# Weighted sum of a graph layer: VectorE scales the rows of two of the ten pairs of a turn

## What was changed

VectorE (`nc.vector`) takes over the products of pairs 4 and 9 of each turn; GpSimd keeps the other eight. VectorE issues such a product right behind the two additions of the same pair (and behind `choose`, which stands at both pairs), for the next turn. A second semaphore, `lent_ready`, counts the products of VectorE, and SyncE and TensorE wait on the one that belongs to the pair. For the first turn VectorE makes both products ahead of its first addition.

```diff
+    LENT_PAIRS = (PAIRS // 2 - 1, PAIRS - 1)
+    POOLS = [p for p in range(PAIRS) if p not in LENT_PAIRS]
...
+        def scaled_by(i, p):
+            if p in LENT_PAIRS:
+                return lent_ready, len(LENT_PAIRS) * i + LENT_PAIRS.index(p) + 1
+            return scaled_ready, len(POOLS) * i + POOLS.index(p) + 1
+
+        def scale(eng, i, p):
+            return eng.tensor_tensor(scaled[:, 2 * p:2 * p + 2, 0:D].rearrange("p s (h d) -> p s h d", d=HD),
+                                     rows_in[:, 2 * p:2 * p + 2, 0:D].rearrange("p s (h d) -> p s h d", d=HD),
+                                     weight[:, bass.ds((PAIRS * i + p) * 2 * HEADS, 2 * HEADS)].rearrange("p (s h) -> p s h", h=HEADS).unsqueeze(3).to_broadcast([P, 2, HEADS, HD]),
+                                     ALU.mult)
...
-                        sp.wait_ge(scaled_ready, PAIRS * i - PAIRS + p + 1)
+                        sp.wait_ge(*scaled_by(i - 1, p))
...
-                    for p in range(PAIRS):
+                    for p in POOLS:
                         pool.wait_ge(landed[p], 16 * i + 16)
                         pool.wait_ge(summed, SLOTS * i - SLOTS + 2 * p + 2)
                         pool.sem_inc(tick, 1)
-                        scale(i, p)
+                        scale(nc.gpsimd, i, p).then_inc(scaled_ready, 1)
...
-                            pe.wait_ge(scaled_ready, PAIRS * i + s // 2 + 1)
+                            pe.wait_ge(*scaled_by(i, s // 2))
...
+                for p in LENT_PAIRS:
+                    ve.wait_ge(landed[p], 16)
+                    scale(nc.vector, 0, p).then_inc(lent_ready, 1)
                 with ve.Fori(0, turns - 1) as i:
                     tiles = tiles_of(nc, nc.vector.engine, e, SLOTS * i, SLOTS)
                     for s in range(0, SLOTS, 2):
                         add_pair(SLOTS * i + s, s, tiles[s:s + 2])
                         if s % FOUR >= MINE - 1:
                             choose(i + 1, s // FOUR)
+                        if s // 2 in LENT_PAIRS:
+                            ve.wait_ge(landed[s // 2], 16 * i + 32)
+                            scale(nc.vector, i + 1, s // 2).then_inc(lent_ready, 1)
```

More of the change, by code:

```diff
@@ L1013, in aggregate_saved @@
         landed = [m.sem(f"landed{p}") for p in range(PAIRS)]
-        apart, pick_ready, chosen, scaled_ready, summed, added, joined, weighed, tick = (
-            m.sem(n) for n in ("apart", "pick_ready", "chosen", "scaled_ready", "summed", "added", "joined", "weighed", "tick"))
+        apart, pick_ready, chosen, scaled_ready, lent_ready, summed, added, joined, weighed, tick = (
+            m.sem(n) for n in ("apart", "pick_ready", "chosen", "scaled_ready", "lent_ready", "summed", "added", "joined", "weighed", "tick"))
         count_ps = m.ps("count_ps")
         sums = (acc, odd)
+        def scaled_by(i, p):
[7 more added lines that the diff above has]
+                                     ALU.mult)
         with nc.Block() as block:
@@ L1034, in _ @@
             def _(pool):
[L1035 to L1039, removed]
-                for p in range(PAIRS):
+                for p in POOLS:
                     pool.wait_ge(landed[p], 16)
-                    scale(0, p)
+                    scale(nc.gpsimd, 0, p).then_inc(scaled_ready, 1)
                 with pool.Fori(1, turns) as i:
-                    for p in range(PAIRS):
+                    for p in POOLS:
                         pool.wait_ge(landed[p], 16 * i + 16)
```

## The program it belongs to

```python
h = jnp.einsum('ni,hio->nho', x, W)          # 3125 nodes, 8 heads x 32
hd = h[dst]
...
e = jnp.exp(alpha - mx[src])
s = jax.ops.segment_sum(e, src, num_segments=n)
att = e / (s[src] + EPS)
out = jax.ops.segment_sum(att[..., None] * hd, src, num_segments=n)
```

## The kernel as it stood

| what | value |
|---|---|
| time, median of three | 3140.63 us |
| profiled execution | 3144.27 us, span 3142.5 us |
| GpSimd's products (L1036) | 220, mean 1.055 us, first start 2518.62 us, 1.0 us of waits for TensorE in all |
| window 2530 to 2580 us, busy | TensorE 45.06, VectorE 40.03, ScalarE 40.71, GpSimd 50.00 us; granted clock 1.00, DMA share 0.89 |
| VectorE's first addition | starts at 2522.34 us |
| loads of rows | the first 21 are issued in 14.41 us from 2515.83 us on; 3.1 us from issue to landing |
| VectorE in the turn from 2607.50 us on | two additions of a pair start 0.34 us apart; pair 1 starts 0.68 us behind pair 0 |

### One profiled run, no edit

One profiled execution on the slowest core, in us unless ns is written; L12 is line 12 of the kernel. 1 busy time (PEld: TensorE's weight loads), 2 busy tenths in 40 slices (PEclk: granted clock), 3 DMA queues, 4 the chain that ended last, 5 costly groups with the idle time before them and its releaser, 6 DMA issues. The chain is left out here.

```text
span 3142.5 us, 62583 instructions
## 1 busy us (share of the span) xinstructions
PE 2193.8 (70%) x15055; PEld 1809.8 (58%) x15056; DVE 1643.8 (52%) x4125; ACT 1443.4 (46%) x3570; POOL 1402.3 (45%) x1441
## 2 busy tenths in 40 slices
PE   4889744444454589999556776777766589949991
PEld 3756423333332479999445665666666467738991
DVE  8899722222222543333555555555555777883336
ACT  6789422222232343434364444444444488742335
POOL 0000365656565223333145555555555199825550
PEclk9999866666666789999777777777777699979995
DMA  2300154322222511111325555555555288672223
GB/s 98 129 11 22 55 164 133 113 78 85 80 85 82 121 52 35 37 37 36 108 89 167 158 158 164 161 164 161 162 160 158 42 279 269 210 256 94 70 68 134
DMA packets 182438, 367.94 MB, mean 117 GB/s; under 512 B 30426, under 2 KB 67716, under 8 KB 182126
## 3 DMA queue, kind: packets, MB, share of 16 engines
q1 hardware_dynamic: 118489, 208.65, 19.5%
q0 software_dynamic: 53760, 148.67, 18.0%
q10 hardware_dynamic: 10133, 9.97, 0.9%
HBM read 275.35 MB, written 91.83 MB: 117 GB/s over the span
## 5 line engine op out<-in xcount | busy, mean ns | idle before, releaser
L843 POOL DMA_INDIRECT scores_rows<-h_gnn,scores_index x440 | 425.1, 966 | 390.0 <-ACT scores_ends L2148 273.6
L937 PE MATMUL sum_ps<-weightsL_w 128*128 128x256 f32 x880 | 318.7, 526 | 372.2 <-issue 190.6
L843 POOL DMA_INDIRECT weightsL_w<-y_gnn,sum_index x440 | 418.9, 952 | 276.8 <-PEq L941 154.7
L937 PEld LDWEIGHTS sum_ps<-weightsL_w 128*128 128x128 f32 x880 | 220.8, 264 | 470.2 <-issue 430.0
L952 DVE TENSOR_TENSOR sums_acc<-sums_acc,sum_ps 128x256 f32 x440 | 185.1, 421 | 500.0 <-remote 312.3
L2090 PE MATMUL scores_diff_ps<-scores_minus,scores_node 128*128 128x128 bf16 x2640 | 359.0, 249 | 90.5 <-issue 89.7
L2090 PEld LDWEIGHTS scores_diff_ps<-scores_minus,scores_node 128*128 128x128 bf16 x2640 | 292.0, 124 | 148.9 <-issue 121.6
L907 ACT ACTIVATE weightsL_w<-all_count_f,all_slot_src 128x128 f32<-128x128 f32 x440 | 133.8, 388 | 491.4 <-PEq L941 443.8
L1546 PE MATMUL expertsL_hid_ps<-sums_acc,expertsL_w 128*128 128x128 f32 x2816 | 335.8, 276 | 4.5 <-DVE sums_acc L1617 2.8
L1597 ACT ACTIVATE sums_acc<-expertsL_hid_ps,expertsL_b 128x128 f32<-128x128 f32 x704 | 197.6, 372 | 300.0 <-PE expertsL_hid_ps L1546 260.9
L2155 ACT ACTIVATE scores_size<-scores_diff_ps 128x512 f32<-128x512 f32 x220 | 129.1, 587 | 439.0 <-remote 342.6
(11 more groups left out here) (438 smaller groups left out, 4352.0 us busy)
## 6 DMA issues: line engine op xcount, KB each, us to landing
saved_gnn<-scores_rows SPq DMA_DIRECT2D x220, 264.0 KB
sum_rows<-saved_gnn SPq DMA_DIRECT2D x220, 264.0 KB, 3.1
weightsL_w<-in_L_ffn_W SPq DMA_DIRECT2D x16, 1024.0 KB
weightsL_w<-in_L_ffn_w SPq DMA_DIRECT2D x32, 512.0 KB, 9.2
scores_lanes<-slot_lanes SPq DMA_DIRECT2D x44, 320.0 KB
sort_low_b<-low_lanes SPq DMA_DIRECT2D x32, 416.0 KB, 3.8
weightsL_w<-ys_L SPq DMA_DIRECT2D x6, 1280.0 KB, 11.4
weightsL_w<-y_gnn,sum_index POOLq DMA_INDIRECT x440
```

Of the source, the lines that this page charges most:

```text
L843: pool.indirect_dma_start(out=self.rows[s] if isinstance(self.rows, list) else self.rows[:, s, :], out_offset=None, in_=table[:, :], in_of ...
L937: last = nc.tensor.matmul(ps[s % banks][:, 0:D], pick[h][:, s % HALF, :], g.rows[s], start=True, stop=True)
```

## Timing with the edit

Change in run time: +1.2%.

The changed kernel takes 3178.14 us, against 3140.63 us before: the ratio of the times, from all runs of both kernels, is 1.0125, with a 95% interval of 1.0103 to 1.0146. By the medians it is slower by 37.5 us, and the time lies above the predicted range. The profiled execution has a span of 3174.6 us, 32.1 us more than before. From here on, "the stage" is the time from VectorE's first copy in it to its last addition over all sums; two lines of the source view of the changed kernel bound it.

What follows compares the result with a forecast made beforehand. The prediction took VectorE's pause plus a chain of matmuls and additions as the limit. It added 21 x 0.4 = 8.4 us and 1 to 2 us at the start, about 10 us: 3150.5 us, range 3143 to 3162.

Steps and rivals of the forecast that it cites:

- its account of the product behind pair 4: Middle of a turn: VectorE's 128x512 product takes about 0.7 us, if the broadcast costs nothing, and VectorE falls that much back.
- By pair 9 about 0.1 us is left: Pairs 4 to 9: VectorE's undisturbed pairs take about 0.68 us against TensorE's 0.9, leaving about 0.1 us of the delay.
- The product at the end of the turn: Behind pair 9, ahead of VectorE's pause: adds about 0.15 us if tile numbers are read meanwhile, otherwise 0.6 to 0.7 us.
- the cheap case: Behind pair 9: the sequencer reads the tile numbers while the product runs; only wait and address arithmetic add, about 0.15 us.
- sum of 0.4 us a turn: Whole turn: both products together add 0.4 us, taken between the two cases behind pair 9; 21 turns give 8.4 us.
- The start: First turn: VectorE waits for the tenth load, first addition about 3 us later, mostly won back; loss 1 to 2 us.
- The claim that relieving GpSimd brings nothing: Each turn: GpSimd is nearly always busy but not the limit; the 2 us removed from it are off the path.

## Review

### Why the prediction was wrong

The prediction was 3150.5 us, slower by about 10 us; the direction held, but the loss was 37.5 us, outside its range of 3143 to 3162 us. The step that failed is its account of the product behind pair 4: it priced the product at 0.7 us and let VectorE make up all but 0.1 us of it by pair 9. The product took 1.48 us, and 1.26 us were left at pair 9.

- **Main cause: VectorE's product behind pair 4 stands behind GpSimd's.** The prediction took 0.7 us for a product of 128x512 from two other instructions of VectorE, during which GpSimd had no product in flight. That is right for the product by itself (0.68 us) and wrong where it stands: in the middle of the turn it took 1.48 us, because GpSimd had started a product 0.12 us earlier and both read two operands from SBUF. With VectorE's product put 0.26 us earlier, ahead of the choice (the 0/1 matrix that VectorE makes), it started first and took 0.68 us; the turn fell from 11.79 to 10.99 us and the stage from 269.8 to 252.7 us. These 17.1 us are about half of the 35.4 us that the stage had lost. With the weight operand of VectorE's products in PSUM, the product took 0.68 us too, and so it did with GpSimd's products replaced by fillings that read nothing. In all three kernels the way from the first addition of pair 0 to that of pair 9 fell by the same 0.80 us. The Trainium skill, in "SBUF — State Buffer", section "Who interferes with whom", says that a VectorE instruction with two SBUF inputs contends with a GpSimd instruction that reads SBUF and not with one that only writes it, that the port pair they share is an exclusive lock, and that issue order decides who blocks. The traces agree: 1.48 us behind a reading GpSimd, 0.68 us with one input in PSUM, 0.68 us while GpSimd only wrote, and 0.68 us when VectorE came first.

- **"By pair 9 about 0.1 us is left" failed even without the collision.** The prediction let VectorE make up the product in the middle of the turn, as its pairs can follow each other in 0.68 us against about 0.9 us of TensorE. With the product ahead of the choice, and so without the collision, the first addition of pair 5 came 0.60 us later than before (4.92 against 4.32 us behind that of pair 0) and that of pair 9 still 0.46 us later (8.28 against 7.82 us). Only 0.14 us were made up. The reason is read from the records and has no run of its own: with five banks TensorE soon stands too. It waited 0.22 us for the first addition of pair 5, and VectorE cannot add what TensorE has not yet made. No run had more banks.

- **The product at the end of the turn lay mostly hidden.** The prediction put 0.15 us on it if the tile numbers are read while it runs, and 0.6 to 0.7 us if not. From pair 9 to the next turn the changed kernel took 2.71 us against 2.53, that is 0.18 us more; with pair 9 alone on VectorE it was 0.31 us. So the cheap case was nearly true. The prediction's sum of 0.4 us a turn became 1.44 us: 0.80 of collision and 0.46 of the product's own length in the middle, 0.18 at the end.

- **The start was under-sized.** Forecast was a first addition 3 us later, of which the first turn wins most back, and 1 to 2 us of loss. It came 5.5 us later (12.0 against 6.4 us behind the first copy): the rows were there 10.0 us behind the copy, and the second product (1.06 us) and 0.91 us at the reading of the tile numbers, which the forecast left out, came on top. The first turn won back only 0.7 us: it grew by 0.8 us (12.68 to 13.45), the others by 1.44. With the first turn's products given back to GpSimd the stage was 3.2 us shorter in the profiled executions, while the times did not tell the two kernels apart.

- **The claim that relieving GpSimd brings nothing held.** TensorE had not waited for it before. GpSimd's own waits rose from 1.0 to 49.5 us in 210 us, and no reader came to wait for it; with its products replaced by fillings of 0.53 us the turn was 10.99 us, as with whole products and VectorE's product ahead of the choice.

The sum of the stage: 17.1 us of collision, 5.5 us of late start, and 21 turns of 0.64 us (10.99 - 10.35), 13.4 us, for the product's own length; together 36.0 us, of which the first turn wins back about 0.6 us: 35.4 us.

### What to carry to other kernels

When work moves from GpSimd to VectorE while GpSimd keeps working, ask whether both read two operands from SBUF and which starts first; a duration taken from a stretch where GpSimd rests does not hold. Two engines whose work is counted from the same event of a turn meet at the same place in every turn, and swapping two instructions can decide who waits. A nearly always busy engine is not the limit if nobody waits for it: in this kernel TensorE and VectorE waited for each other over five banks, and of 0.60 us that VectorE lost in the middle of a turn only 0.14 us were made up.

### What was not expected of the hardware

- The wait behind the other engine is part of the recorded duration, not idle time before it: the same form shows 678 ns at its shortest and 1482 ns at its longest. A mean (1080 ns in the groups from 2525 to 2785 us) hides it; shortest and longest show it.
- The engine that starts first loses nothing (0.68 us for VectorE, 1.05 us for GpSimd), and the blocked one waits until the first is nearly through: VectorE lost 1.48 - 0.68 = 0.80 us of the 0.93 us that GpSimd's product still had to run.
- An instruction of VectorE given out ahead of the reading of twenty registers runs in part while they are read: a product of 0.68 us there made the turn 0.31 us longer when it was the only one on VectorE, and the end of the turn 0.18 us longer in the changed kernel. With its weight operand in PSUM it was 0.04 us (2.57 against 2.53 us); why it is less is not shown.
